# Counting edges over fifty ranges of destinations, and value products in groups of tiles

## The chip, the cores and the metric

The kernel runs on one core of a Trainium2 chip. The metric is the device time of one execution in microseconds (us), lower is better; the time before is 2749.73 us, the median of three runs.

## What is computed

Four graph layers follow each other on a graph of 1250 nodes with 512 features and 20000 edges (`src`, `dst`, sorted by `dst`). Only the first one and the preparation for all of them are touched:

```python
HW = h @ W
s = HW @ a[:OUT_F, 0]; t = HW @ a[OUT_F:, 0]
e = leaky_relu(s[row] + t[col], negative_slope=0.2)        # row = src, col = dst
att = segment_softmax(e, row)                              # max, exp, sum, divide
agg = segment_sum(att[:, None] * h[col], row)
out = silu(agg) @ base_w.T + einsum('nip,oip->no', basis(agg), spline_w)
```

The kernel does no gather. It first counts how many edges run between each pair of nodes, which gives a dense 1250 by 1250 matrix; every segment sum is then a dense product, with a mask made of the logarithm of the counts.

## The kernel before

Nodes are in ten tiles of 125 (`TP`), and edges in 160 chunks of 125 (`EC`). TensorE is `pe`, VectorE `dve`, ScalarE `act`, SyncE `sp`.

Counting. For each tile of destinations `d`, only the chunks that may hold such destinations are visited, in batches of four (`U`). A table of first batch and number of batches per tile is computed on the chip at the start (lines 919 to 949, with one product on TensorE, L1381). For a visit, VectorE writes two one-hot matrices, `one_src` (125 edges by 1250 sources, L954) and `one_dst` (125 edges by 125 destinations, L955), and TensorE adds their product into three banks (512, 512 and 226 columns, L1391). The first batch is written out, the others run in a loop of dynamic length (L966, L1431). Each tile reads its two table numbers into registers (L960, L961, and L1425 on TensorE). With this input it is 49 batches, so 196 visits. VectorE may be four visits ahead of TensorE (`hot_used`).

Between the batches TensorE does items. An item of a finished tile transposes up to four blocks of the counts (L1419), which ScalarE copies out (L628) and takes the logarithm of (L629). Three items `t` multiply the row `t` of the attention (L1410), and an item `s` computes `s` for all nodes in 40 products of one column each (L1414). ScalarE copies each tile's counts (L607). SyncE stores them, plain and transposed. The products L1385 before the counting make the vectors for `s` and `t`.

Attention of layer 0. VectorE, for each tile of rows: score and mask (`prepare`: L992, L993, L997), then `divide` (L982 to L986); ScalarE the exponential between them (L649); TensorE transposes the tile (`turn_p`, L1448), ScalarE places it (`place0`, L655), and `multiply0` makes 40 products of 125 columns (L1467), which `take0` copies (L659). `prepare(0)`, `prepare(1)` and `divide(0)` stand in this order. Three slots hold the tiles, and `prepare(t)` waits for the transpose of `t - 3`. Before it TensorE makes the products L1474.

Then comes the spline part (L1545), whose weights `pslot` SyncE loads three at a time after the counting, and whose basis functions ScalarE and VectorE compute ahead. The count matrix comes back from memory for it (`ct_in`, needed at the third step).

The order on each engine is that of the text, and every dependence between engines is a semaphore written by hand.

Of the kernel before, what the change touches and what calls it, by code (L numbers as in the profile page):

```python
# [18 lines left out]
BF16 = mybir.dt.bfloat16  # L19
# [13 lines left out]
U = 4  # L33
EB = EC // U
# [12 lines left out]
R1 = 4  # L47
NP = 1280
# [12 lines left out]
def shape_constants():  # L61

    freqs = np.zeros((64, 3), np.float32)
    freqs[:, 0] = np.tile(np.arange(1, 33, dtype=np.float32) * np.float32(TWO_PI / 16), 2)
    freqs[32:, 1] = 0.25
    freqs[32:, 2] = np.pi / 2
    feature = np.arange(F).reshape(FC, 128).T
    head_of = (feature[:, :, None] // C1 == np.arange(H1)).astype(np.float32)

    minus_centre = np.tile(3.5 - np.arange(8, dtype=np.float32), (128, 1))  # L70
    batch = np.tile(np.arange(EB, dtype=np.float32), T)[None]
    return {
        "ident": np.eye(128, dtype=np.float32), "freqs": freqs, "head_of": head_of,
        "minus_centre": minus_centre, "batch_first": batch - (EB - 1), "batch_end": batch + 1,
    }


def program(nc, a, out):

    ctx = ExitStack()  # L80
    with ctx:
# [10 lines left out]
        count_t_dram = scratch("count_t_dram", (T, TP, N))  # L92
# [33 lines left out]
        def column(n):  # L126
# [23 lines left out]
        table = sb("table", [1, 2 * T], I32)  # L150
# [8 lines left out]
        iota32 = PT[:, 0:N].bitcast(I32)  # L159
        iota16 = VH[:, 0:N // 2].bitcast(I16)  # L160
        one_src = oth[:, 0:U * N // 2].bitcast(BF16).rearrange("p (u n) -> p u n", u=U)
        one_dst = oth[:, 2500:2500 + U * TP // 2].bitcast(BF16).rearrange("p (u n) -> p u n", u=U)
        zero_bf = oth[:, 2800:2800 + 64].bitcast(BF16)
        ones_bf = oth[:, 3100:3102].bitcast(BF16)
        rows = oth[0:1, 3740:5000]
        edge_i = WS[:, 0:2 * EC].bitcast(I32)
        src_f = WS[:, 400:400 + EC]
        dst_f = WS[:, 600:600 + EC]
        ge_bf = WS[:, 800:800 + T * EC // 2].bitcast(BF16).rearrange("p (t k) -> p t k", t=T)
        in_tile = WS[:, 1600:1600 + T * EC // 2].bitcast(BF16).rearrange("p (t k) -> p t k", t=T)  # L170
        in_batch = WS[:, 2400:2400 + T * EB // 2].bitcast(BF16)
        u_wide = WS[:, 3200:3200 + FC * TP].rearrange("p (c k) -> p c k", c=FC)
        ct = [PT[:, N * i:N * (i + 1)] for i in range(R)]
        cb = [PT[:, N * (R + i):N * (R + i + 1)] for i in range(R)]
        t_row, t_row02 = QK[:, 0, :], QK[:, 1, :]
        pt0 = [WS[:, 2500 + N * i:2500 + N * (i + 1)].rearrange("p (j c) -> p j c", j=T) for i in range(2)]
# [36 lines left out]
        count_ps = [psA, psB]  # L213
# [7 lines left out]
        blocks_B = psB[:, 0:T * 128].rearrange("p (j c) -> p j c", c=128)  # L221


        tick = sem("tick")
        const_in, edges_in, batch_in, ident_in, x_in, xt_in = (
            sem(n) for n in ("const_in", "edges_in", "batch_in", "ident_in", "x_in", "xt_in"))
        iota_done, graph_dve, memb_sum, table_ready = sem("iota_done"), sem("graph_dve"), sem("memb_sum"), sem("table_ready")
        hot_ready = [sem(f"hot_ready{d}") for d in range(T)]
        hot_used = [sem(f"hot_used{d}") for d in range(T)]
        ct_counted, ct_copied, item_ready, item_taken, cb_copied = (  # L230
            sem(n) for n in ("ct_counted", "ct_copied", "item_ready", "item_taken", "cb_copied"))
        ct_out = [sem(f"ct_out{i}") for i in range(R)]
        cb_out = [sem(f"cb_out{i}") for i in range(R)]
# [41 lines left out]
        G1, A1 = T, T  # L275
        G3, A3 = T + N1, T + N1 // 2
# [16 lines left out]
        def rounds(d):  # L293

            return [(d, 0, 4), (d, 4, 8), (d, 8, T)]

        def side_items(d):

            return [("t", c) for c in range(len(COLS)) if d == 4 + c] + [("s", 0)] * (d == 7)

        def items_after_first_batch(d):

            return (rounds(d - 2)[2:] if d >= 2 else []) + side_items(d)

        def items_after_tile(d):

            return rounds(d - 1)[:2] if d >= 1 else []

        LAST_ITEMS = rounds(T - 2)[2:] + rounds(T - 1)
# [79 lines left out]
        def _(sp):  # L389
            sp.dma_start(edge_i[0:TP, :], a["edges"]).then_inc(edges_in, 16)  # L390
            sp.dma_start(rows[:, 0:T * EB], a["batch_first"]).then_inc(batch_in, 16)
            sp.dma_start(rows[:, T * EB:2 * T * EB], a["batch_end"]).then_inc(batch_in, 16)
# [17 lines left out]
            for d in range(T + 1):  # L410
                if d < T:
                    sp.wait_ge(ct_copied, d + 1)
                    rows_out(count_t_dram[d], ct[d % R], ct_out[d % R])
                if d >= 1:
                    e = d - 1
                    sp.wait_ge(cb_copied, 3 * d)
                    rows_out(count_dram[:, :, TP * e:TP * (e + 1)].rearrange("j p c -> p j c"),
                             cb[e % R].rearrange("p (j c) -> p j c", j=T), cb_out[e % R])
            for i in range(R):
                n = len(range(i, T, R))  # L420
                sp.wait_ge(ct_out[i], 32 * n)
                sp.wait_ge(cb_out[i], 32 * n)
            for i in range(3):
                sp.dma_start(pslot[i], a["spline_w"][i]).then_inc(w_in[i], 16)
# [5 lines left out]
            for t in range(T):  # L430
                sp.dma_start(M[0:112, t, :], count_t_dram[t][0:112]).then_inc(ct_in, 16)
                sp.dma_start(M[112:TP, t, :], count_t_dram[t][112:TP]).then_inc(ct_in, 16)
            for n in range(3, 2 * NB):
                sp.wait_ge(basis_used, n - 2)
# [149 lines left out]
        def _(pool):  # L584
            pool.iota(iota32[:, :], [[1, N]], base=0, channel_multiplier=0).then_inc(iota_done, 1)
# [12 lines left out]
        def _(act):  # L598
            act.dma_start(a_cols, a["L0_a"]).then_inc(w0_in, 16)
            act.dma_start(wslot[2], a["L0_WT"].rearrange("(c p) f -> p c f", p=128)).then_inc(w0_in, 16)  # L600
            act.dma_start(ident[:, :], a["ident"]).then_inc(ident_in, 16)

            def copy_counts(d):
                act.wait_ge(ct_counted, d + 1)
                if d >= R:
                    act.wait_ge(ct_out[d % R], 32 * (d // R))
                act.activation(ct[d % R][0:TP, :], count_ps[d % 2][0:TP, 0:N], ACT.Copy).then_inc(ct_copied, 1)  # L607
# [3 lines left out]
            def take_item(what):  # L611
# [5 lines left out]
                if what[0] == "t":  # L617
                    c0, w0 = COLS[what[1]]
                    act.activation(t_row[0:TP, c0:c0 + w0], bank[0:TP, 0:w0], ACT.Copy)
                    act.activation(t_row02[0:TP, c0:c0 + w0], bank[0:TP, 0:w0], ACT.Copy, scale=SLOPE).then_inc(item_taken, 1)  # L620
                elif what[0] == "s":
                    act.activation(s08[0:TP, :], bank[0:TP, 0:T], ACT.Copy, scale=1.0 - SLOPE).then_inc(item_taken, 1)
                else:
                    d, j0, j1 = what
                    blocks = bank[0:TP, 0:128 * (j1 - j0)].rearrange("p (j c) -> p j c", c=128)[:, :, 0:TP]
                    if d >= R and j0 == 0:
                        act.wait_ge(cb_out[d % R], 32 * (d // R))
# [1299 lines left out]
```

## Time and profile before

| | us |
|---|---|
| median of three runs (2749.22 to 2753.62) | 2749.73 |
| the profiled execution | 2754.73 |
| its span, first to last instruction | 2752.4 |
| start until the first count products | 16.8 |
| counting, until VectorE begins the attention scores | 157.6 |
| from there until the last value product of layer 0 | 117.9 |
| everything behind it | 2460.1 |

The profiled execution's time is its span and 2.3 us around it. The third to sixth number are stretches of the span; their bounds are in the chain of waits and in the timeline. The page lists for each engine its busy time and, in 40 slices of the span, its busy tenths. The counting lies in the first three slices. TensorE is busy 2658.4 us of the span (97%), VectorE 1594.6 (58%), ScalarE 1109.1 (40%).

### The profile page before, as it was taken

To read this page: it belongs to the slowest core of one execution; us is meant where nothing else is said; L and a number is where in the kernel's file an instruction comes from. 1 tells how busy PE (TensorE), PEld (TensorE's weight loads), DVE (VectorE), ACT (ScalarE), POOL (GpSimd) and SP (SyncE) were. 2 spreads that over 40 slices of the span, in tenths; PEclk is the share of its full clock that TensorE was granted. 3 is DMA by queue.
4 is the path that set the end of the run, shared out by engine and by line. 5 is a ranking of instruction groups with operands and counts; after the bars stand their busy time and mean duration, and the time that the engine had idled before them with its cause. 6 is when DMAs were issued, how large, how long until landed. Compare 5 with 4: busy or idle time off the path is not lost.

```text
span 2752.4 us, 39645 instructions
## 1 busy us (share of the span) xinstructions
PE 2658.4 (97%) x15785; PEld 1670.7 (61%) x15785; DVE 1594.6 (58%) x2637; ACT 1109.1 (40%) x1482; POOL 115.0 (4%) x95
## 2 busy tenths in 40 slices
PE   8989999998999799999999999999999999999998
PEld 5769544458977544666644666644566644566654
DVE  8674686637999544645445544454544554454553
ACT  2233454426988622544311544311534411444411
POOL 0000000001000001000010100010100010100010
PEclk9989999998999899999999999999999999999999
DMA  5243211101122302656502655602656601665702
GB/s 167 73 156 108 60 61 61 61 33 39 32 59 63 94 31 59 168 139 153 121 18 67 164 134 135 149 18 57 147 139 139 166 18 31 153 142 136 185 1 75
DMA packets 181131, 262.41 MB, mean 95 GB/s; under 512 B 27627, under 2 KB 130282, under 8 KB 178528
## 3 DMA queue, kind: packets, MB, share of 16 engines
q1 hardware_dynamic: 180141, 258.87, 36.4%
q8 instruction: 122, 2.00, 0.3%
q10 hardware_dynamic: 816, 1.12, 0.1%
q14 instruction: 52, 0.43, 0.1%
HBM read 225.49 MB, written 34.44 MB: 94 GB/s over the span
## 4 chain that ended last, share of the span: by engine, by line
PE 89%; DVE 4%; ACT 3%; issue 3%; DMA 1%; DVEq 0%; SPq 0%; ACTq 0%
PE psA L1761 12%; PE psC L1778 7%; PE psB L1805 7%; PE psB L1798 5%; PE psB L1778 5%; PE psD L1734 5%; PE psC L1734 5%; PE psB L1545 3%; PE psA L1545 3%; PE psC L1872 2%; PE psB L1593 2%; PE psD L1872 2%; PE psC L1545 2%; PE psD L1545 2%; PE psB L1391 2%
## 5 line engine op out<-in xcount | busy, mean ns | idle before, releaser
L855 ACT ACTIVATE MP<-MP,cols 125x1250 f32<-125x1250 f32 x160 | 214.1, 1338 | 426.3 <-DVE cols L1277 426.3
L1778 PE MATMUL psC<-MP 32*128 32x320 f32 (+1 forms) x1280 | 371.7, 439 | 6.6 <-DVE MP L1289 6.6
L1778 PE MATMUL psD<-MP 32*128 32x320 f32 (+1 forms) x1280 | 371.7, 439 | 0.0
L1778 PE MATMUL psB<-MP 32*128 32x290 f32 (+3 forms) x2560 | 371.7, 429 | 0.0
L1778 PEld LDWEIGHTS psB<-MP 32*128 32x128 f32 (+1 forms) x2560 | 293.3, 187 | 12.0 <-issue 0.3
L1289 DVE STREAM_TRANSPOSE MP<-MP 128x1280 f32<-128x1280 f32 x160 | 241.4, 1509 | 60.6 <-PE psB L1778 60.6
L1778 PEld LDWEIGHTS psC<-MP 32*128 32x128 f32 (+1 forms) x1280 | 234.2, 188 | 53.5 <-issue 19.6
L1277 DVE CUSTOM_DVE_ANT_0 MP<-psA,OT 125x1250 f32<-125x1250 f32 x107 | 156.2, 1460 | 182.6 <-PE psA L1761 177.5
L860 ACT ACTIVATE MP<-MP,cols 125x1250 f32<-125x1250 f32 x160 | 214.0, 1338 | 89.7 <-DVE cols L1282 89.7
L1778 PEld LDWEIGHTS psD<-MP 32*128 32x128 f32 (+1 forms) x1280 | 234.2, 188 | 0.0
L1805 PE MATMUL psB<-XT,WS 128*128 128x512 f32 (+1 forms) x576 | 216.3, 518 | 4.0 <-ACT MP L850 4.0
L1761 PE MATMUL psA<-QK 128*125 128x512 f32 (+1 forms) x480 | 184.0, 518 | 4.9 <-DVE cols L1277 2.6
L1761 PE MATMUL psA<-MP 128*125 128x512 f32 (+1 forms) x480 | 184.4, 519 | 3.3 <-DVE cols L1277 3.0
L595 POOL TENSOR_TENSOR X<-X,bias 125x512 f32<-125x512 f32 x80 | 100.1, 1271 | 1942.1 <-DVE MP L1241 1219.5
L1805 PEld LDWEIGHTS psB<-XT,WS 128*128 128x128 f32 x576 | 105.9, 189 | 86.7 <-issue 79.7
L1798 PEld LDWEIGHTS psB<-WS,XT 128*128 128x128 f32 (+1 forms) x1280 | 149.7, 189 | 12.8 <-issue 12.3
L1798 PE MATMUL psB<-WS,XT 128*128 128x128 f32 (+1 forms) x1280 | 155.9, 277 | 0.0
L834 ACT ACTIVATE cols<-moments,eps 125x1 f32<-125x1 f32 x90 | 26.5, 295 | 309.1 <-DVE moments L1224 309.1
L1761 PEld LDWEIGHTS psA<-QK 128*125 128x125 f32 x480 | 86.2, 187 | 105.5 <-issue 96.9
L1734 PE MATMUL psC<-WS,OT 128*125 128x512 f32 x320 | 144.6, 594 | 4.1 <-DVE OT L1310 4.1
L1761 PEld LDWEIGHTS psA<-MP 128*125 128x125 f32 x480 | 85.1, 187 | 100.5 <-issue 94.4
L1734 PE MATMUL psD<-WS,OT 128*125 128x512 f32 x320 | 143.9, 592 | 0.0
(310 smaller groups left out, 4463.3 us busy)
## 6 DMA issues: line engine op xcount, KB each, us to landing
OT<-mask_dram SPq DMA_DIRECT2D x107, 546.9 KB
MP<-mask_dram SPq DMA_DIRECT2D x53, 546.9 KB
MP<-value_dram SPq DMA_DIRECT2D x192, 128.0 KB, 4.5
MP<-in_spline_w SPq DMA_DIRECT2D x18, 1024.0 KB, 5.0
MP<-value_dram SPq DMA_DIRECT2D x64, 256.0 KB, 7.4
WS<-in_m_w SPq DMA_DIRECT2D x8, 1024.0 KB, 9.6
OT<-mask_dram SPq DMA_DIRECT2D x107, 63.5 KB
value_dram<-VH SPq DMA_DIRECT2D x48, 128.0 KB, 2.9
```

The costliest lines, as they stand in the source:

```text
L595: pool.tensor_tensor(X[0:TP, t, :], X[0:TP, t, :], bias3[0:TP, :], ALU.add).then_inc(bias3_added, 1)
L855: act.activation(p, p, ACT.Exp, bias=own(shift2, i), scale=-1.0, accum_out=own(den2, i)).then_inc(exped, 1)
L860: act.activation(p, p, ACT.Copy, scale=own(inv2, i)).then_inc(prob_ready, 1)
L1277: dve.tensor_tensor_reduce(strip_p[i % 2][0:TP, 0:N], psA[0:TP, 0:N], mask_slot[i % 3][0:TP, :], -1.0, NO_ROW, ALU.add, ALU.min, own(shift ...
L1289: dve.transpose(turned_at(n, t), strip_p[i % 2].rearrange("p (c x) -> p c x", x=128)).then_inc(turned, 1)
L1545: mm = pe.matmul(bank, basis[n % 3][:, c, TP * i:TP * (i + 1)], pslot[n % 3][:, c, :], start=(k == 0 and c == 0), stop=(k == NB - 1 and c ...
L1734: mm = pe.matmul(acc[t % 2][0:TP, :], tile_of(OT, f, t), w[:, f, :], start=(f == 0), stop=(f == FC - 1))
L1761: mm = pe.matmul(psA[0:TP, c0:c0 + w0], q[:, TP * t:TP * (t + 1)], k[:, c0:c0 + w0], start=True, stop=True)
L1778: mm = pe.matmul(strip_ps[a_][:, 0:T * w], values4[32 * a_:32 * a_ + rows, block, :], p_t[32 * a_:32 * a_ + rows, :, c, 32 * k:32 * k + w] ...
L1798: mm = pe.matmul(piece_ps[0:nodes.stop - nodes.start, DH * k:DH * (k + 1)], XT[:, f, nodes], wslot[2][:, f, DH * h:DH * (h + 1)], start=(f ...
L1805: mm = pe.matmul(piece_ps[:, 0:w0], wslot[s][:, f, DH * (h + 1):DH * (h + 2)], XT[:, f, c0:c0 + w0], start=(f == 0), stop=(f == FC - 1))
L1872: mm = pe.matmul(acc[k % 2][:, 0:w0], wslot[1][:, f, 128 * o:128 * (o + 1)], XT[:, f, c0:c0 + w0], start=(f == 0), stop=(f == FC - 1))
```

## The change

A window is now 25 destinations (`DW`), so there are 50. Sources are folded: node `s` becomes part `s // 250` and remainder `s % 250`. The key of an edge is part times 2048 plus destination. One one-hot has 250 columns (remainder), the other 125 (five parts by 25 destinations), and one product of 250 columns makes a window's counts. A window has three visits written out (`head`, two windows of buffers) and a loop of one or more visits with one buffer (`loop_src`, `loop_key`). With this input a window touches 4 or 5 chunks: 208 visits, of which 58 in loops. Behind each of the 150 written-out visits TensorE makes two products of 256 columns whose result nobody reads.

The table (first chunk, number of extra visits, sum of the extras before) is 150 numbers, computed on 80 and 50 partitions with seven small TensorE operations. It is read into registers 30 numbers at a time, on VectorE and on TensorE, at every tenth window. One number per window and engine is still checked at run time.

Two windows make a pair (500 columns, three banks in turn). Each pair is copied once, and its four blocks are transposed in one item after the next pair. The item `s` is gone: `u_wide` gets a 128th column, so the items `t` deliver `s` as a row, which goes through memory into a column. `ident` is loaded ahead of the weights.

`multiply0` works on groups of 1, 2, 4 and 3 tiles (125, 250, 500, 375 columns), one feature block at a time, with `turn_p` between the blocks. `divide(0)` moves between `raw(1)` and `masked(1)`. Two of the three first spline weights are loaded only after the last value product, and the count matrix comes back in 50 pieces and not in 20.

```diff
+GROUPS0 = ((0, 1), (1, 3), (3, 7), (7, T))
+TURNS0 = {1: (1,), 2: (2,), 4: (3,), 5: (4,), 6: (5,), 7: (6,), 8: (7,), 9: (8,), 10: (9,)}
@@ sync
-            for i in range(3):
-                sp.dma_start(pslot[i], a["spline_w"][i]).then_inc(w_in[i], 16)
+            sp.dma_start(pslot[0], a["spline_w"][0]).then_inc(w_in[0], 16)
...
+            for n in range(1, 2 * NB):
+                if n == 1:
+                    sp.wait_ge(acc_ready, A1)
@@ vector, counting
-                dve.tensor_scalar(one_src[0:TP, u, :], iota16[0:TP, :], src_f[0:TP, bass.ds(chunk, 1)], None, ALU.is_equal)
-                dve.tensor_scalar(one_dst[0:TP, u, :], iota16[0:TP, TP * d:TP * (d + 1)], dst_f[0:TP, bass.ds(chunk, 1)], None,
-                                  ALU.is_equal).then_inc(hot_ready[d], 1)
+                dve.tensor_scalar(src_slot, iota16[0:TP, :], src_q[0:TP, bass.ds(chunk, 1)], None, ALU.is_equal)
+                return dve.tensor_scalar(key_slot, key16[0:TP, :], float(DW * w), edge_key[0:TP, bass.ds(chunk, 1)], ALU.add, ALU.is_equal)
+            for w in range(WINDOWS):
+                if w % LOADED == 0:
+                    _, loaded = nc.values_load_multi_w_load_instructions(table[0:1, 3 * w:3 * (w + LOADED)], engines=[mybir.EngineType.DVE])
+                chunk, extras, before = loaded[3 * (w % LOADED):3 * (w % LOADED) + 3]
...
+                head(w, 0, chunk)
+                with dve.Fori(0, extras) as r:
+                    dve.wait_ge(loop_used, before + r + 1)
...
+                    one_hot(w, b, loop_src[0:TP, :], loop_key[0:TP, 0:TP]).then_inc(loop_ready, 1)
+                for k in range(1, HEADS_W):
...
+                    head(w, k, b)
@@ tensor, counting
+            def count_head(w, k):
+                pe.wait_ge(head_ready, HEADS_W * w + k + 1)
+                bank = bank_A[w // 2 % 3][0:TP, QW * (w % 2):QW * (w % 2 + 1)]
+                pe.matmul(bank, head_key[0:TP, w % 2, k, 0:TP], head_src[0:TP, w % 2, k, :],
+                          start=(k == 0), stop=(k == HEADS_W - 1)).then_inc(head_used, 1)
+                for _ in range(2):
+                    pe.matmul(warm_ps[:, 0:256], warm_f[:, 0:128], warm_f[:, 0:256], start=True, stop=True)
@@ vector, attention
-            prepare(0)
-            prepare(1)
-            for t in range(T):
+            raw(0)
+            masked(0)
+            raw(1)
+            divide(0)
+            masked(1)
+            raw(2)
+            masked(2)
+            for t in range(1, T):
@@ tensor, value products
-            for t in range(T + 1):
-                if t < T:
+            turn_p(0)
+            for k in range(A1):
+                multiply0(k)
+                for t in TURNS0.get(k, ()):
                     turn_p(t)
-                if t >= 1:
-                    multiply0(t - 1)
```

## Rows read from the trace of the kernel before

**Rows 1.** The page: granted clock in 40 slices, chain by engine
```profile
PEclk9989999998999899999999999999999999999999
...
PE 89%; DVE 4%; ACT 3%; issue 3%; DMA 1%; DVEq 0%; SPq 0%; ACTq 0%
```
**Rows 2.** Stretches: us, busy of each engine, clock, DMA share, GB/s
```profile
28.50:167.40 138.90, 138.00 (x752) 93.07 (x753) 113.01 (x366) 37.55 (x65) 0.00 (x0) 0.95 0.34 98
...
292.30:463.40 171.10, 171.10 (x400) 74.73 (x399) 135.38 (x92) 89.51 (x48) 0.00 (x0) 1.00 0.16 56
```
**Rows 3.** Chain of waits, counting: start, us, engine and line
```profile
9.91 6.92 PE psD L1385 x32
...
55.00 0.44 PE psC L1419 x4
55.44 2.13 PE psB L1391 x12
...
70.69 3.70 PE psD L1410 x8
...
119.93 13.08 PE psD L1414 x80
```
**Rows 4.** Timeline, VectorE: start, duration, line, operation, shapes
```profile
12.70 0.16 DVE L942 TENSOR_SCALAR OT<-OT 1x10 f32<-1x10 f32 x1
...
12.89 0.16 DVE L944 TENSOR_TENSOR OT<-OT 1x10 f32<-1x10 f32 x1
...
23.45 0.54 DVE L954 TENSOR_SCALAR OT<-VH,WS 125x1250 bf16<-125x1250 int16 x1
23.90 0.25 DVE L955 TENSOR_SCALAR OT<-VH,WS 125x125 bf16<-125x125 int16 x1
24.07 0.54 DVE L954 TENSOR_SCALAR OT<-VH,WS 125x1250 bf16<-125x1250 int16 x1
```
**Rows 5.** Waits from 15 to 170 us: total, times, longest
```profile
DVE OT L954 <- PE psB L1391: 19.3, 10, 13.4
```
**Rows 6.** Lines of VectorE's sequencer: ns min/median/max, first and last start
```profile
L954 DVEq FUSED_REGOPS  x2: 57/66/75, 15.2 to 15.5; - x2
...
L966 DVEq MOVE  x1: 50/50/50, 16.2 to 16.2; - x1
...
L960 DVEq TENSOR_LOAD <-table x10: 300/304/549, 13.6 to 155.1; - x10
```
**Rows 7.** Chain of waits, two table numbers read one after the other
```profile
26.22 0.32 DVEq L960
...
26.86 0.30 DVEq L961
```
**Rows 8.** Stretch of the one-column products, columns as in rows 2
```profile
120.00:133.00 13.00, 13.00 (x81) 13.00 (x82) 0.92 (x4) 0.65 (x2) 0.00 (x0) 0.66 0.23 63
```
**Rows 9.** Timeline: a logarithm of the counts, the first scores, two later ones
```profile
170.07 0.70 ACT L629 ACTIVATE MP<-psD,tiny 125x500 f32<-125x500 f32 x1
...
174.43 1.52 DVE L992 SCALAR_TENSOR_TENSOR MP<-QK,cols 125x1250 f32<-125x1250 f32 x1 [6.85 <-ACT MP L629]
...
190.12 1.51 DVE L992 SCALAR_TENSOR_TENSOR MP<-QK,cols 125x1250 f32<-125x1250 f32 x1
...
195.74 1.52 DVE L992 SCALAR_TENSOR_TENSOR MP<-QK,cols 125x1250 f32<-125x1250 f32 x1
```
**Rows 10.** Chain of waits, value products and spline products
```profile
190.26 2.46 PE psB L1448 x10
...
213.23 1.09 PE psB L1448 x10
214.32 8.93 PE psC L1467 x80
...
302.64 3.43 PE psC L1545 x8
```
**Rows 11.** The page: loads of the spline weights, KB, us to landing
```profile
MP<-in_spline_w SPq DMA_DIRECT2D x18, 1024.0 KB, 5.0
```

More of the change, by code:

```diff
@@ L32 @@
 EC = E // TP
-U = 4
-EB = EC // U
+PARTS, QW = 5, N // 5
+DW = TP // PARTS
+WINDOWS = N // DW
+PAIRS = WINDOWS // 2
+HEADS_W = 3
+PAD = 4
+LOADED = 10
+ER = EC // 2
+KEY = 2048
 BIG = 1e30
@@ L167, in program @@
[L167 to L174, printed above, removed]
+        iota32 = PT[:, 7000:7000 + QW].bitcast(I32)
@@ L958, in _ @@
[L958 to L971 removed]
+            dve.wait_ge(graph_dve, 17)
@@ new lines, in _ @@
+            dve.tensor_scalar(part_f[0:TP, :], src_f[0:TP, :], float(QW), None, ALU.is_ge).then_inc(graph_dve, 1)
+            dve.wait_ge(table_turned, 1)
+            dve.tensor_reduce(first, psC[0:WINDOWS, 0:EC], AX_X, ALU.min).then_inc(graph_dve, 1)
+            dve.tensor_reduce(end, psC[0:WINDOWS, EC:2 * EC], AX_X, ALU.max).then_inc(graph_dve, 1)
+            dve.wait_ge(graph_dve, 20)
+            dve.tensor_scalar(first, first, 200.0, float(EC - 1), ALU.add, ALU.min).then_inc(graph_dve, 1)
@@ new lines, in _ @@
+            dve.scalar_tensor_tensor(part_f[0:TP, :], src_f[0:TP, :], 2.0 * QW, part_f[0:TP, :], ALU.is_ge, ALU.add).then_inc(graph_dve, 1)
+            dve.wait_ge(graph_dve, 22)
+            dve.tensor_tensor(spare, end, first, ALU.subtract).then_inc(graph_dve, 1)
+            dve.scalar_tensor_tensor(part_f[0:TP, :], src_f[0:TP, :], 3.0 * QW, part_f[0:TP, :], ALU.is_ge, ALU.add).then_inc(graph_dve, 1)
+            dve.wait_ge(graph_dve, 24)
+            dve.tensor_scalar(extra, spare, -float(HEADS_W), 1.0, ALU.add, ALU.max).then_inc(graph_dve, 1)
@@ L1377, in _ @@
         def _(pe):
[L1378 to L1381 removed]
+            pe.sem_inc(loop_used, 1)
+            pe.wait_ge(ident_in, 16)
+            pe.wait_ge(graph_dve, 15)
+            for k in range(4):
+                mm = pe.transpose(psC[0:WINDOWS, ER * k:ER * (k + 1)], holds[:, k, :], ident[0:ER, 0:ER])
+            mm.then_inc(table_turned, 1)
+            pe.wait_ge(graph_dve, 25)
+            each = psC[0:1, 2 * EC:2 * EC + 3 * WINDOWS].rearrange("p (w k) -> p k w", k=3)
+            pe.matmul(each[:, 0, :], first, ident[0:WINDOWS, 0:WINDOWS], start=True, stop=True)
+            pe.matmul(each[:, 1, :], extra, ident[0:WINDOWS, 0:WINDOWS], start=True, stop=True)
+            pe.matmul(each[:, 2, :], extra, window[0:WINDOWS, WINDOWS + 4:], start=True, stop=True).then_inc(table_turned, 1)
             pe.wait_ge(w0_in, 32)
@@ L1386, in _ @@
             mm.then_inc(u_ready, 1)
-            pe.wait_ge(table_ready, 2)
-            def count(d, u, first):
-                for c, w in COLS:
-                    mm = pe.matmul(count_ps[d % 2][0:TP, c:c + w], one_dst[0:TP, u, :], one_src[0:TP, u, c:c + w], start=first, stop=False)
-                return mm
+            pe.wait_ge(table_ready, 1)
             item = [0]
@@ new lines, in _ @@
+            for w in range(WINDOWS):
+                if w % 2 == 0 and w >= 6:
+                    pe.wait_ge(ct_copied, w // 2 - 2)
+                if w % LOADED == 0:
+                    _, loaded = nc.values_load_multi_w_load_instructions(table[0:1, 3 * w:3 * (w + LOADED)], engines=[mybir.EngineType.PE])
+                _, extras, before = loaded[3 * (w % LOADED):3 * (w % LOADED) + 3]
+                before = nc.s_assert_within(before, 0, EC * WINDOWS)
+                extras = nc.s_assert_within(extras, 1, EC, skip_runtime_bounds_check_because="the table holds 1 to EC as extra")
+                count_head(w, 0)
+                with pe.Fori(0, extras) as r:
+                    pe.wait_ge(loop_ready, before + r + 1)
+                    bank = bank_A[w // 2 % 3][0:TP, QW * (w % 2):QW * (w % 2 + 1)]
+                    pe.matmul(bank, loop_key[0:TP, 0:TP], loop_src[0:TP, :], start=False, stop=False).then_inc(loop_used, 1)
+                for k in range(1, HEADS_W):
+                    count_head(w, k)
+                if w % 2:
+                    for what in items_after(w // 2):
+                        do_item(what)
@@ L1443, in turn_p @@
+            do_item(("b", PAIRS - 1))
             def turn_p(i):
```

387 lines of the change are left out of this document (193 added, 194 removed).

## The prediction

> **What bounds the kernel now.** I read the page first, then the chain of waits, then each engine's work by stretches, then the timeline of the counting. The chain is TensorE for 89% of the span, at a granted clock near full in most slices [rows 1]. So a saving counts where it shortens TensorE's chain. In the stretches, TensorE has work of some kind all through the counting and through the spline part [rows 2]. The last one, 171.10 us without a gap, shows that what ends earlier in front moves the rest forward by as much.
>
> In the counting, "busy" hides two limits. VectorE starts one visit's two one-hots every 0.62 us (23.45 to 24.07) [rows 4]; four visits of TensorE, 5000 columns, take 2.13 us or 0.53 each [rows 3], so VectorE is the slower one while the loop runs. Against that VectorE waits for TensorE where the items stand; most of 19.3 us is one wait of 13.4 [rows 5], and that is the 13.08 us of one-column products [rows 3]. From the end of L1385 (9.91 + 6.92 = 16.8 [rows 3]), where the count products begin, to VectorE's first score (174.4 [rows 9]) it is 157.6 us.
>
> **Start.** TensorE now does the table's small operations ahead of L1385. VectorE's chain to them is some twenty dependent short operations; such a step costs 0.19 us (12.70 to 12.89) [rows 4], and the longer ones about 0.3. With the load of the edges as before I get the seventh TensorE operation ready at 10.8 us, against 9.91 for the start of L1385 now, and these 32 products still take 6.92 us [rows 3]. The table is written at about 11.4. TensorE's first visit then starts at 17.8 us, 1.0 later than now. Loading the identity first also lies in this.
>
> **A window of the counting.** A start-to-start time of 0.455 us for 1250 elements and 0.165 for 125 [rows 4] gives 0.13 us fixed and 0.26 ns an element, so 0.195 us for 250 elements. The key operation has a second arithmetic step that no such row shows. Bounds: 0.165 us as now, or 0.30 if it runs at a quarter of the speed per element. I take 0.165, since shape and types are the same. One visit is 0.36 us, and 208 visits in 50 windows are 1.50 us a window.
>
> The sequencer could be slower. It issued eight such operations, with their register work, between 15.2 and 16.2 us, up to the set-up of the loop [rows 6]: 0.25 us a visit. Three written-out visits with their waits are 0.8 us, the loop with its set-up and branch 0.6, and the check of one number 0.25. That is 1.7 us, above the 1.50 of the engine. I take 1.75, with bounds of 1.50 (all of it hidden) and 2.3 (no overlap at the loop's edges).
>
> TensorE in a window: a written-out visit has 250 + 256 + 256 = 762 columns, at 0.426 ns each [rows 3] 0.325 us; three are 0.97 us. The loops add 1.16 x 0.107 = 0.12, and two of a pair's four transposes 0.22 [rows 3]. With 1.3 us TensorE is below VectorE, so the unused products cost nothing while VectorE needs 1.75; without this cover they would cost 150 x 0.218 = 33 us. As five visits or so are prepared when TensorE begins, 48.8 windows x 1.75 = 85.4 us remain.
>
> **What is added to it.**
> - Reading 30 numbers. The trace shows only single numbers: 0.30 us for the load [rows 6], 0.64 from one to the next with its check [rows 7]. Bounds for 30 at once: 0.3 us, if it is one trip, and 30 x 0.33 = 9.9, if it is a trip each. No row is near; I take 3 us, between the two. The operations in VectorE's queue cover 0.7, and the first of the five reads lies beside L1385: 4 x 2.3 = 9.2 us.
> - Eight windows have a second loop visit, which waits for TensorE to release the one buffer. I estimate 0.4 us each, from the product's 0.1 and the two handovers: 3.2 us.
> - Three items `t` at 3.70 us [rows 3], of which VectorE's lead of about 1.8 us covers half: 5.7 us. The item `s` (13.08) is gone, its column rides with `t`. The way of `s` through memory has 14 pairs of time.
> - The clock is low at first, as now: 1.5 us.
> - The end: the last pair is copied, transposed, copied and put through the logarithm: 2.9 us, by 0.70 us for a ScalarE operation of 500 columns [rows 9].
>
> Sum: 85.4 + 9.2 + 3.2 + 5.7 + 1.5 + 2.9 = 107.9, so VectorE's first score stands at 17.8 + 107.9 = 125.7 us and not at 174.4. Gain 48.7 us. Three banks and three slots for the pairs leave ScalarE and the stores 10 us for each, and ScalarE needs 1.9 of the 3.5 us of a pair.
>
> **Attention and value products.** Now they take 117.9 us (174.4 to 292.3). VectorE needs 5.62 us a tile (190.12 to 195.74) [rows 9]. With `divide(0)` moved up, the first transposes start 8.6 us after the first score and not 15.8 (190.26 less 174.43 [rows 9, 10]). But TensorE then waits for VectorE: I followed each step through, with 1.09 us for a tile's transposes, 0.223 us for a product of 125 columns (8.93 for 40, two rows each) and 0.858 for one of 512 (3.43 for four) [rows 10], so 0.42 for 250, 0.84 for 500 and 0.63 for 375. Tile by tile the products of one group cover the preparation of the next. At the start ScalarE places tile 0 only behind the exponential of tile 1, and the clock is low; ahead of the group of four TensorE waits 1.3 us for the last placement. The last value product ends 110.5 us after the first score. Gain 7.4 us. The grouping alone is worth 160 x few ns = 5 us of it.
>
> The two spline weights that load later are issued at the last value product, land in 5.0 us [rows 11], and are first needed 17.2 us later (20 products of 0.858). The 50 pieces of the counts, issued by SyncE at an estimated 0.5 us each, are ahead of them in SyncE's order, but run beside 50 us of products. Both cost nothing; without that cover it would be 5 us and 25 us.
>
> **Sum.** 2752.4 - 48.7 - 7.4 = 2696.3 us of span, 2698.6 with the 2.3 around it. The profiled execution is 5.0 us above the median of the three runs, so I say 2694 us.
>
> **Two rules of the skill.** The Trainium skill (Runtime: NRT & Kernel Launch, Instruction fetch mechanics) says that loading registers costs some 200 ns per register even in bulk; that is told for loads from HBM, and here they come from SBUF. As an estimate by it, 30 registers would be 6 us, and the time 2706. The trace's single load of 300 ns [rows 6] doesn't decide it. The same skill (VectorE: DVE Perf Modes, the TRN2 errata) says that a fixed cost is paid per instruction and advises tiles of at least 512 elements. This speaks against 250 and 125; the trace agrees with its 0.13 us, but here the short ones replace longer ones at nearly the same number (416 for 392), so they still gain.
>
> **Rivals.**
> - The sequencer is the limit: 2.3 us a window, +27 us, 2721. For it: operations four times shorter than before between the same branches. Against it: rows 6. Chance 0.12.
> - Each number of a read is a trip of its own, 0.33 us: 4 x (9.9 - 0.7) and 3.5 at the start are 40.3 in place of 9.2, so 2725. Chance 0.12.
> - The unused products don't hold the clock. In the one-column products the granted clock was 0.66 of full, though TensorE was never idle [rows 8]. At 1.2 GHz a visit is 0.635 us, a window 2.6, the items `t` 7.4: the first score at 173, so only 9 us gained, 2741. Against it: 762 columns per visit keep the array in use for over 70% of the time. Chance 0.05.
> - VectorE's short operations run at one element a step: 0.3 us more per visit, 2743. Against it: L955 does not. Chance 0.02.
> - Slower than before: each of the 30 numbers costs the full 0.64 us of a single one [rows 7], 19.2 us a read on VectorE. Four times 18.5, and 12.8 at the start, are 86.8 in place of 9.2: 2771 us. It decides from 0.50 us a number on, where 150 of them eat the whole gain. Against it: most checks are left out. Chance 0.04.
> - The change does as it says, with the sum above: 0.65.
>
> **Range.** The forecast's own bounds: 12 us down with 1.50 us a window, 10 with reads of 0.3 us and 4 with cheaper waits give 2668. Upward the first two rivals end at 2725, and some of both is possible, 2738. So 2668 to 2738. A measurement of this kernel tells 0.2% (5.5 us) from no change. Faster by more than that 0.95, within it 0.01, slower 0.04.
>
> **What would show it.** Right: VectorE's first score at 115 to 140 us; one-hots of 250 elements starting 0.195 us before the next operation; reads of 30 numbers at 1 to 5 us; TensorE waiting for VectorE in the counting; clock at 0.9 or more there; 110 us from there to the last value product; the same 171 us behind it. Wrong: windows of over 2.3 us, a clock of 0.5, long waits of VectorE for TensorE, or a wait for `pslot` in the spline part.

## The result and the profile after

The changed kernel takes 2733.74 us (median of four runs, 2731.95 to 2740.45), the kernel before 2751.68 beside it (2749.22 to 2756.74): ratio 0.9931, 95% interval 0.9913 to 0.9949. It is faster by 18 us, where 56 were forecast, and 2734 lies inside the range of 2668 to 2738. The profiled execution took 2740.45 us with a span of 2738.6. A second trace of the same kernel (the run `again`, below) has a span of 2729.7; its counting is 1 us longer, and what separates the two spans lies behind 2000 us, where nothing was changed. So traces are compared by two milestones: VectorE's first score, and the first spline product. One of the eight executions of `again` took 5207.22 us at a lower clock and is left out of its median.

The page of the changed kernel, its span, clock and chain [rows 1]:

```profile
span 2738.6 us, 38466 instructions
...
PEclk8989999999999899999999999999999999999999
...
PE 86%; DVE 4%; issue 4%; ACT 3%; SPq 2%; DMA 2%; DVEq 0%; ACTq 0%
```

Against [rows 1], "issue" has grown from 3% to 4%, DMA from 1% to 2%, and SyncE from nothing to 2%. The growth lies in the counting. The chain of waits there, with the value products that follow (columns as in [rows 3]):

```profile
14.71 14.20 SPq L410
...
34.42 2.93 SPq L417
37.39 12.75 DMA count_t_dram<-MP
50.22 0.59 ACT MP L628
...
53.05 6.87 issue
...
106.14 6.83 issue
...
161.85 1.52 DVE MP L1034
...
174.35 4.34 PE psC L1524 x20
...
272.51 2.58 PE psA L1602 x6
```

The first score stands at 161.85 us. It was 174.43 [rows 9] and was forecast at 125.7, so the counting gained 12.6 us and not 48.7. From there to the first spline product it is 272.51 - 161.85 = 110.7 us, where 110.5 were forecast. The span is 42.3 us over the forecast of 2696.3. Of these, 36.2 lie in the counting. Another 6.0 lie behind the first spline product: that part, whose work is unchanged, takes 2466.1 us here, against 2460.1 before and 2456.0 in `again`. It differs as much among the runs below (2449 to 2466 us where nothing in front of it disturbs it), so a few microseconds between two spans prove nothing by themselves. The error to be explained lies in the counting, and there the chain names two suspects at once: a store that landed at 50.2, and twice some 7 us in which an engine waits for its own sequencer.

The waits from 15 to 160 us (total, times, longest) [rows 5]:

```profile
PEld psA L1473 <- DVE OT L992: 28.2, 56, 7.3
DVE OT L991 <- PE psA L1490: 27.6, 16, 11.6
DVE OT L991 <- issue: 21.2, 7, 7.8
ACT MP L628 <- DMA count_t_dram<-MP: 18.6, 1, 18.6
```

ScalarE's copy of the fourth pair waits once, 18.6 us, for the store of the first pair, whose slot it reuses. VectorE waits 21.2 us for its sequencer. The lines of the reads of 30 numbers, VectorE's and TensorE's (ns min/median/max, first and last start) [rows 6]:

```profile
L1001 DVEq TENSOR_LOAD <-WS x5: 2314/2570/7753, 10.8 to 135.6; - x5
...
L1482 PEldq TENSOR_LOAD <-WS x5: 2582/2877/7729, 15.2 to 136.1; - x5
```

On both engines the reads for windows 0, 20 and 40 last 2.3 to 2.9 us, and those for windows 10 and 30 last 7.1 to 7.8.

The loop itself does what was forecast. ScalarE's timeline where no read, second loop visit or item stands in between, and VectorE's two one-hots of a visit [rows 4]:

```profile
99.31 0.59 ACT L628 ACTIVATE MP<-psA 125x500 f32<-125x500 f32 x1 [2.18 <-PE psA L1473]
...
102.93 0.59 ACT L628 ACTIVATE MP<-psA 125x500 f32<-125x500 f32 x1 [1.81 <-PE psA L1473]
...
106.55 0.59 ACT L628 ACTIVATE MP<-psA 125x500 f32<-125x500 f32 x1 [1.81 <-PE psA L1473]
```

```profile
40.05 0.29 DVE L991 TENSOR_SCALAR OT<-VH,WS 125x250 bf16<-125x250 int16 x1
40.25 0.25 DVE L992 TENSOR_SCALAR OT<-VH,WS 125x125 bf16<-125x125 int16 x1
40.41 0.28 DVE L991 TENSOR_SCALAR OT<-VH,WS 125x250 bf16<-125x250 int16 x1
```

A pair of windows takes 3.62 us, 1.81 each (forecast 1.75). The one of 250 elements starts 0.20 us before the next operation (0.195), the one with the second arithmetic step 0.16 (0.165).

Three stretches of the changed kernel (columns as in [rows 2]): the wait for the store, the second long read, and 171.10 us of the spline part:

```profile
31.60:50.20 18.60, 9.17 (x49) 5.37 (x49) 6.80 (x32) 0.02 (x1) 0.00 (x0) 0.86 0.63 173
106.10:114.00 7.90, 1.07 (x10) 0.77 (x7) 0.29 (x3) 1.74 (x3) 0.00 (x0) 0.75 0.16 48
292.30:463.40 171.10, 171.10 (x400) 74.82 (x399) 124.93 (x88) 81.11 (x44) 0.00 (x0) 1.00 0.17 60
```

In the first two TensorE, VectorE and ScalarE are each idle for about half of the time or more; no engine's work is the limit there. The third is full, as before [rows 2].

Why the store is late shows in SyncE's timeline, here of the kernel **before**:

```profile
13.93 0.33 SPq L399 DMA_DIRECT2D X<-in_x  x1
14.30 14.23 SPq L400 DMA_DIRECT2D bv_all<-in_b_skip  x1
28.57 1.12 SPq L401 DMA_DIRECT2D bias<-in_L_b  x1
29.74 3.29 SPq L402 DMA_DIRECT2D condT<-in_noise  x1
33.08 1.79 SPq L404 DMA_DIRECT2D WS<-in_W_gatT  x1
34.91 0.50 SPq L407 DMA_DIRECT2D count_t_dram<-MP  x1
```

SyncE was held 14.2 us at one issue, right behind the 2.5 MB of `x`, and issued the first store at 34.9 us. The kernel before did not feel it. The changed one copies its first pair at 23.1 us:

```profile
23.08 0.59 ACT L628 ACTIVATE MP<-psA 125x500 f32<-125x500 f32 x1 [2.32 <-PE psA L1473]
```

SyncE begins to issue that pair's store at 34.4, and the store lands at 50.2. So of the 26.5 us between the copied pair (23.7) and the landing, 10.7 are the late issue, and 15.8 the issue and the transfer themselves. The long row of SyncE stood in the trace of before to be read.

### The profile page after: what moved, and what is told of

Same layout as the page of the kernel before. It is cut to its first block, busy times and chain, and to the rows that moved or that the text cites. A ratio compares the mean times of both kernels' runs of the same rounds, so it can differ in the third digit from the quotient of the medians.

```text
span 2738.6 us, 38466 instructions
## 1 busy us (share of the span) xinstructions
PE 2600.5 (95%) x15124; PEld 1601.5 (58%) x15124; DVE 1556.2 (57%) x2662; ACT 1111.2 (41%) x1492; POOL 113.2 (4%) x96
## 4 chain that ended last, share of the span: by engine, by line
PE 86%; DVE 4%; issue 4%; ACT 3%; SPq 2%; DMA 2%; DVEq 0%; ACTq 0%
PE psA L1818 12%; PE psC L1835 7%; PE psB L1862 7%; PE psB L1855 5%; PE psB L1835 5%; PE psD L1791 5%; PE psC L1791 5%; PE psB L1602 3%; PE psA L1602 3%; PE psC L1929 2%; PE psB L1650 2%; PE psD L1929 2%; PE psC L1602 2%; PE psD L1602 2%; PE psC L1524 2%
## 5 line engine op out<-in xcount | busy, mean ns | idle before, releaser
L1818 PE MATMUL psA<-MP 128*125 128x512 f32 (+1 forms) x480 | 190.3, 532 | 10.8 <-DVE cols L1326 10.6
L1855 PEld LDWEIGHTS psB<-WS,XT 128*128 128x128 f32 (+1 forms) x1280 | 149.8, 189 | 12.6 <-issue 12.3
L865 ACT ACTIVATE cols<-moments,eps 125x1 f32<-125x1 f32 x90 | 26.5, 295 | 309.1 <-DVE moments L1273 309.1
## 6 DMA issues: line engine op xcount, KB each, us to landing
WS<-in_m_w SPq DMA_DIRECT2D x8, 1024.0 KB, 10.9
```

Source lines behind the costliest of these rows:

```text
L1818: mm = pe.matmul(psA[0:TP, c0:c0 + w0], q[:, TP * t:TP * (t + 1)], k[:, c0:c0 + w0], start=True, stop=True)
L1855: mm = pe.matmul(piece_ps[0:nodes.stop - nodes.start, DH * k:DH * (k + 1)], XT[:, f, nodes], wslot[2][:, f, DH * h:DH * (h + 1)], start=(f ...
```

## The experiments

The theory at this point: long reads, the late store and the loop's second visits make the 36 us. The rivals are told with each run. "First score" is the start of VectorE's first score. Every ratio is against the kernel before on the same chip.

**again: the changed kernel once more.** No edit.

> The changed kernel as it is, for a second trace. Of the five reads of 30 table numbers, the first trace has three at 2.3 to 2.9 us (windows 0, 20, 40) and two at 7.1 to 7.8 us (windows 10 and 30). Theory A (the place of the numbers in memory: 120 bytes from one group to the next, so every second group starts 8 bytes off a multiple of 16) expects the same two slow ones again, in every execution. Rival B (transfers that pass at that moment) expects other lengths or other windows. Theory S (SyncE is still issuing the bias loads of 14.2, 1.9 and 2.8 us when the first pairs are ready, so ScalarE waits 18.6 us for the stores of pair 0) expects that wait again within 2 us. The last block of layer 3 was 6 us longer in the first trace than before the change; I expect that to be gone, and 2730 to 2736 us.

Measured: 2732.58 us, ratio 0.9928 (0.9906 to 0.9951), first score 163.0, first spline product 273.7. The same two windows have the long reads (8.8 and 7.2 us on VectorE), and ScalarE waits 20.5 us for the store. Both recur, so they belong to the kernel. The runs below are compared with this trace.

**table16: the place of the table numbers.** The 30 numbers of each group start at a multiple of 16 bytes. In the changed kernel they follow each other directly, 120 bytes a group, so the groups of windows 10 and 30 start 8 bytes beside one.

```diff
-        table = WS[0:1, 2500:2500 + 3 * WINDOWS].bitcast(I32)
+        table = WS[0:1, 2500:2500 + 32 * WINDOWS // LOADED].bitcast(I32)
...
-                    _, loaded = nc.values_load_multi_w_load_instructions(table[0:1, 3 * w:3 * (w + LOADED)], engines=[mybir.EngineType.PE])
+                    _, loaded = nc.values_load_multi_w_load_instructions(table[0:1, 32 * w // LOADED:32 * w // LOADED + 3 * LOADED], engines=[mybir.EngineType.PE])
```

> Only the table's layout is changed: each group of 30 numbers starts at a multiple of 128 bytes behind byte 10000, so at a multiple of 16 bytes. Theory A: all five reads take 2.3 to 2.9 us on both engines; the read at window 30 gives back 4.7 us and up to 2 more of low clock, that at window 10 4.8 us of TensorE's; 9 to 11 us faster than the changed kernel. Rival B: the two reads stay at 7 us and the time stays.

Measured: 2724.18 us, ratio 0.9898 (0.9869 to 0.9928). First score 153.8, 9.2 us earlier. VectorE's line of the reads:

```profile
L1001 DVEq TENSOR_LOAD <-WS x5: 2312/2324/3236, 10.9 to 127.8; - x5
```

No read is long any more; the longest takes 3.2 us. The groups now lie 128 bytes apart, so this could still be the spacing; the next run takes that apart.

**table8: the same spacing, each group 8 bytes further.** The edit of table16 with 2502 in place of 2500.

> The edit: the five groups of table numbers lie 128 bytes apart as in the run table16, but each starts 8 bytes past a multiple of 16. Theory A (the place of the first number decides: 2.3 to 3.2 us for 30 numbers at a multiple of 16, 7 to 9 us elsewhere): all five reads of VectorE and all five of TensorE's sequencer last 7 to 9 us, also that of window 0, which was 2.3 to 2.6 us in every run so far; the first one-hots then begin some 5 us later, and the first score comes at 176 to 186 us (before the change 174, the changed kernel 162 to 163, of whose reads two of five are long: three more long reads of some 5 us each are 15, part of it beside other waits), the time 2738 to 2755 us. Theory B (the spacing of the groups, or which window they belong to, and not the place in 16 bytes, made table16 fast): the reads stay at 2.3 to 3.2 us and the first score at 152 to 156 us.

Measured: 2750.09 us, ratio 0.9977 (0.9957 to 0.9997): the gain of the change is nearly gone. First score 173.0, a little before what was expected (176 to 186). All ten reads are long:

```profile
L1001 DVEq TENSOR_LOAD <-WS x5: 7093/7164/7509, 10.8 to 142.1; - x5
...
L1482 PEldq TENSOR_LOAD <-WS x5: 7404/7565/7753, 14.7 to 142.7; - x5
```

Theory A holds and B falls. With the same numbers, the same count and the same spacing, 8 bytes cost 19.2 us at the first score (173.0 - 153.8), 3.8 us a group. In the changed kernel the short groups lie 240 bytes apart, so a multiple of 32 bytes is not needed.

**biaslate: three broadcast loads behind the stores.** `b_skip`, `L2_b` and `noise` are issued behind the loop of the count stores and not ahead of it.

```diff
-            sp.dma_start(bv_all[0:TP, :], a["b_skip"].partition_broadcast(TP)).then_inc(bias_in, 16)
...
             for p in range(PAIRS + 2):
...
+            sp.dma_start(bv_all[0:TP, :], a["b_skip"].partition_broadcast(TP)).then_inc(bias_in, 16)
...
```

> Only the three broadcast loads of the biases and the noise move on SyncE, from ahead of the count stores to behind them. Theory S: the first store is issued at about 24 us and not at 34.4, the wait of 18.6 us for it falls to under 3, and the kernel is 14 to 16 us faster than the changed kernel. Rival Q (not the issue but the transfers already queued, 2.5 MB of x and 1 MB of W_gat behind 2.5 MB of xT, hold the stores back): the first store lands only at 40 us or later, and the gain is 5 to 9 us.

Measured: 2724.11 us, ratio 0.9898 (0.9866 to 0.993), first score 158.1, 4.9 earlier. SyncE's timeline:

```profile
14.99 0.33 SPq L409 DMA_DIRECT2D X<-in_x  x1
18.95 10.59 SPq L411 DMA_DIRECT2D WS<-in_W_gatT  x1
29.57 3.81 SPq L414 DMA_DIRECT2D count_t_dram<-MP  x1
```

The long issue is not that of the broadcast. The next load in line, an ordinary one, is held too, for 10.6 us and until the same time, 29.5 us. What holds it is not shown. From 15 to 29.5 us the DMA engines move 113 GB/s, which is some 1.6 MB, so SyncE may come free when most of the 2.5 MB of `x` are out; no run varied what was queued.

The first store is issued at 29.6 us, not at the 24 of theory S, and the wait for it is 13.6 us and not under 3. It lands at 45.0, 15.4 us after the start of its issue, about as long as in the changed kernel (15.8). The numbers of rival Q fit, or nearly (landing at 40 or later, gain of 5 to 9 us: it is 4.9 at the first score and 8.5 by the medians). So the late issue is only one part of the late landing, and the length of the transfer the other; that queued loads make it long, as Q says, was not tested by itself.

**ring8: more slots for the first pairs.** The first eight pairs have a buffer each, so none waits for a store; the later ones share three as before. Not printed here are the buffers themselves and a wait of VectorE for the five added stores ahead of the first score.

```diff
-                if p >= R:
-                    act.wait_ge(ct_out[p % R], 32 * (p // R))
+                if p >= 8:
+                    act.wait_ge(ct_out[ct_slot(p)], 32 * (1 + (p - 8) // R))
```

> Only the number of buffers for the copied counts of the first pairs is raised from 3 to 8, SyncE stays as it is. Both S and Q say that ScalarE then doesn't wait for a store before pair 8: the store of pair 0 must only land by about 50 us, as it did. 14 to 17 us faster than the changed kernel. If the stores of counts then pile up and the wait only moves to pair 8, the gain is under 8 us.

Measured: 2719.52 us, ratio 0.9883 (0.984 to 0.9926), first score 152.1, 10.9 earlier. ScalarE no longer waits for a store. The copies of the fourth and fifth pair, in `again` and then in ring8:

```profile
51.32 0.59 ACT L628 ACTIVATE MP<-psA 125x500 f32<-125x500 f32 x1 [20.53 <-DMA count_t_dram<-MP]
...
53.78 0.62 ACT L628 ACTIVATE MP<-psA 125x500 f32<-125x500 f32 x1
```

```profile
34.32 0.59 ACT L635 ACTIVATE MP<-psA 125x500 f32<-125x500 f32 x1 [3.30 <-PE psA L1481]
...
40.68 0.59 ACT L635 ACTIVATE MP<-psA 125x500 f32<-125x500 f32 x1 [0.57 <-PE psA L1481]
```

The gain is less than the wait of 20.5 us and less than the 14 to 17 expected, because the wait had covered other work. The fourth pair waits 3.3 us for its own products. The fifth takes 6.36 us and not 2.46: its item `t` had run during the wait, which gives back 3.9. The sixth, with the long read of window 10 (now 8.7 us), takes 14.8 us and not 12.8, another 2.0.

**all3: the three edits together.**

> The three edits together: table groups at multiples of 16 bytes, bias loads behind the count stores, 8 buffers for the first pairs. If each removes its own wait, the first score, at 161.9 to 163.0 us in the changed kernel, comes at 141 to 145 us: 9.2 less for the table, 10.9 less for the buffers (measured one at a time), and nothing more for the bias loads, whose wait the buffers hide. 2712 to 2716 us, so 38 to 42 us faster than before the change. The rest to my forecast (first score at 125.7 us) is then the windows themselves. If the table's reads only filled time in which ScalarE waited for the store anyway, the gain of the two is under 16 us and the first score stays above 146 us.

Measured: 2710.16 us (2709.01 to 2711.41), ratio 0.9855 (0.9838 to 0.9871), first score 142.0, first spline product 252.4. The first score is as expected, the time 2 us below. The waits of the counting, and two stretches of it:

```profile
DVE OT L998 <- PE psA L1498: 15.0, 14, 2.9
...
DVE OT L998 <- issue: 13.2, 7, 3.8
```

```profile
60.00:100.00 40.00, 31.87 (x207) 21.37 (x207) 29.68 (x138) 14.44 (x26) 0.00 (x0) 0.96 0.32 89
100.00:142.00 42.00, 35.20 (x247) 25.06 (x245) 33.08 (x156) 18.48 (x33) 0.00 (x0) 0.96 0.41 121
```

This beats both kernels: 1.5% under the one before, where the change alone gives 0.7%. Of the 37.3 us between `again` and the forecast (163.0 - 125.7) the two causes held 21.0. That is near the 20.1 of table16 and ring8 alone (9.2 + 10.9); the 4.9 of biaslate don't come on top, since they are part of the same wait.

**moreloop: one more visit of the loop in each window.** It adds an empty second or third loop visit, so that its price can be read from 50 of them.

```diff
-  dve.tensor_scalar(extra, spare, -float(HEADS_W), 1.0, ALU.add, ALU.max)
+  dve.tensor_scalar(extra, spare, 1.0 - float(HEADS_W), 2.0, ALU.add, ALU.max)
```

> Every window gets one more loop visit, of a chunk that holds none of its destinations, so 258 visits and 108 in loops; the counts stay the same. It prices one further loop visit with its single buffer. Theory L (the second visit of a loop waits until TensorE has released the one buffer, in a round trip of VectorE and TensorE): 1.0 to 1.4 us each, as the pairs with such a window are 1.0 to 1.4 us longer (4.6 to 5.0 against 3.6 us); the 50 visits make the first score 50 to 65 us later, less what is hidden in the wait for the store: 205 to 228 us. My forecast had 0.4 us each on top of 0.36, so 0.76: first score at 195 to 201 us.

Measured: 2809.9 us in its one execution, first score 238.5, 75.5 later than `again`: 1.5 us for each of the 50 visits, above what either side expected (first score at 228 at most). A stretch of it:

```profile
60.00:110.00 50.00, 35.08 (x139) 21.96 (x137) 22.04 (x101) 9.70 (x17) 0.00 (x0) 0.60 0.17 51
```

TensorE and VectorE take turns: the loop has one buffer, and VectorE is busy for only 22 of 50 us. At a clock of 0.60 TensorE's turns take longer, so 1.5 is probably too much for the eight second visits of the changed kernel, where the clock is 0.90 from 60 to 106 us. Their price is read from all3, in the next section.

**ungroup: value products tile by tile, in the new order.**

```diff
-GROUPS0 = ((0, 1), (1, 3), (3, 7), (7, T))
+GROUPS0 = tuple((t, t + 1) for t in range(T))
```

The transposes now stand one block into each tile's products, and three buffers serve the transposed tiles in turn.

> The value products are made tile by tile again (125 columns, 40 products a tile), with the changed kernel's order of divide(0) and of transposes between the blocks. The time from the first score to the last value product was 117.9 us before and 110.7 in the changed kernel; the forecast split these 7.2 into 5 for the width and 2 for the order. So 115 to 116 us in the trace, and 4 to 6 us slower than the changed kernel. If the gain is all of the order, it stays at 111.

Measured: 2753.08 us, ratio 1.0002 (0.999 to 1.0014), first score 163.4. That is some 20 us slower than the changed kernel, where 4 to 6 were expected. The products start on the spline at 283.0, so the stage takes 119.6 us and not 110.7: the groups are worth 8.9 us of it. It is also 1.7 us more than the 117.9 before the change, so in this arrangement the new order brings nothing without the groups. The chain then holds something new:

```profile
237.00 3.29 DMA mask_dram<-MP
...
291.33 0.96 SPq L448
292.34 13.11 DMA MP<-in_spline_w
...
305.58 12.50 PE psA L1602 x24
```

SyncE issues the 50 pieces of the counts at 1.0 us each, starts on them some 20 us later than in `again`, and is done at 292.3. Only then come the late spline weights, which land after 13.1 us. TensorE waits 5.3 us for them, and the first 24 products behind that wait take 12.50 us in place of 10.30. By 445 us TensorE is 16.9 us behind `again` (445.12 against 428.18). Of the 23.6 us between the spans, the other 6.7 come later, in stages that are the same.

**nowarm: without the unused products.**

```diff
-                for _ in range(2):
-                    pe.matmul(warm_ps[:, 0:256], warm_f[:, 0:128], warm_f[:, 0:256], start=True, stop=True)
```

> The two unused products behind each written-out visit are left out, nothing else. The forecast says that TensorE has 0.5 us a window to spare with them, so leaving them out saves nothing where VectorE is the limit. Theory C (they hold the granted clock): without them the clock in the counting falls to the lower of its levels, transposes and items t take twice as long, and the products L1531 as well; 4 to 15 us slower than the changed kernel. Rival (they only lengthen TensorE's answers to VectorE): the loop's round trip gets shorter by 0.2 us a window and more, and the kernel is 3 to 10 us faster.

Measured: 2733.74 us, ratio 0.9939 (0.9922 to 0.9957), first score 165.6, 2.6 later than `again`. One stretch without the products, and the same of `again`:

```profile
100.00:140.00 40.00, 30.07 (x96) 17.59 (x96) 27.20 (x126) 12.61 (x23) 0.00 (x0) 0.50 0.40 112
```

```profile
100.00:140.00 40.00, 27.72 (x181) 18.91 (x178) 26.07 (x122) 13.94 (x24) 0.00 (x0) 0.87 0.40 114
```

The products hold the clock: 0.87 of 2.4 GHz, against 0.50, the lower level of 1.2 GHz. The time does not show it: neither the loss of 4 to 15 us that theory C expected nor the gain of 3 to 10 of its rival came, and the intervals overlap.

**all3_repeat and all3_nowarm: the same question where VectorE waits for less.** The first is all3 unchanged, the second all3 with the edit of nowarm.

> The kernel all3 once more, as the partner of the run without unused products beside it: 2707 to 2714 us, first score at 140 to 144 us.

> The edit: all3 without the two unused products behind each visit. In the changed kernel their removal showed in the granted clock (0.83, 0.60 and 0.50 in the stretches of the counting against 0.80 to 0.93) and not in the time (2.6 us later at the first score, within what repeats differ by), but there the counting also waited for a store and for long reads. Theory C (the products hold the clock, and where VectorE no longer waits for other things the slower TensorE shows): first score at 145 to 155 us, time 2713 to 2722 us. Theory D (TensorE's slower products fit under VectorE's 1.8 us per window at either clock, so the unused products bring nothing but cost nothing): first score at 140 to 144 us, time within 3 us of all3, and the clock low all the same. If the clock stays above 0.9 without them, both fall.

Measured: all3_repeat 2710.63 us (ratio 0.9854, 0.9826 to 0.9882), first score 142.8. all3_nowarm 2729.76 (0.9908, 0.9885 to 0.9931), first score 143.1, at this clock:

```profile
60.00:100.00 40.00, 34.09 (x111) 20.68 (x111) 29.64 (x138) 14.69 (x28) 0.00 (x0) 0.57 0.31 85
100.00:142.00 42.00, 36.61 (x122) 22.39 (x120) 32.97 (x156) 17.31 (x31) 0.00 (x0) 0.50 0.41 119
```

In the counting theory D holds: the low clock costs 0.3 us there. Yet the kernel is 19 us slower by the medians. Of the 12.5 us between the spans only 1.2 have come by the first spline product (254.4 against 253.2); the rest comes in stages whose code is the same. So the slower time that theory C expected came without its mechanism, and it is beyond its 2722. Where it comes from stays open. In nowarm the same edit left the part behind the first spline product at 2455.5 us, as in `again` (2456.0); in all3_nowarm that part takes 2466.4, as it did in the first trace of the changed kernel (2466.1), which has the products. So a lasting effect of the missing products is not shown.

## Why the prediction was wrong, step by step

- **The start**: 17.8 us forecast. TensorE's first visit came at 19.0. The small products were done at 10.4 (forecast 10.8), but L1441 then waited 1.8 us for the load of its weights, a wait that has no term of its own in the forecast, and began at 12.2. Off by 1.2.
- **A window**: 1.75 us forecast, 1.81 measured; over 48 windows 2.9 us. The steps under it (0.195 and 0.165 us, no price for the second arithmetic step) are right, and the sequencer rival (2.3 us) falls.
- **"Three banks and three slots for the pairs leave ScalarE and the stores 10 us for each"**: this is the step that failed. It took a store's time from its place in the loop and never asked when SyncE could issue the first one, nor how long it would then take. The issue came at 34.4 us, with SyncE held at an earlier one, and the store landed at 50.2, 26.5 us behind the copied pair where the forecast allowed 10. Cost: a wait of 18.6 us, of which 10.9 were to be had by itself (ring8); the rest had covered other work.
- **"I take 3 us" for a read of 30 numbers**: the term was right for six of the ten reads (2.3 to 2.9 us) and wrong for four (7.1 to 7.8). It assumed one price, but there are two, and the place in memory chooses. Cost 9.2 us (table16). The rival of 0.33 us a number came nearer for the long reads than the forecast did. The Trainium skill (Runtime: NRT & Kernel Launch, Instruction fetch mechanics) gives some 200 ns a register, for loads from HBM. These reads from SBUF lie on both sides of it: 77 to 96 ns a number at a multiple of 16 bytes in the changed kernel (2.31 and 2.88 us for 30), 236 to 258 beside one (7.09 us in table8, 7.75 here). The Trainium skill (VectorE: DVE Perf Modes, the TRN2 errata) says that each VectorE operation on SBUF pays a fixed cost, and advises at least 512 elements. The trace has the fixed part, 0.16 us for 125 elements and 0.20 for 250, and the forecast had it as well.
- **The second loop visit at "0.4 us each"**: mis-sized. In all3, five pairs whose only addition is such a visit are 1.0 to 1.5 us longer than 3.62, 1.2 on average, so eight are 9.8 us and not 3.2. The handover of the one buffer between VectorE and TensorE was priced too low.
- **The items `t`**: 5.7 us for three forecast; in all3 the two pairs with nothing else beside one take 6.36, 2.7 more each, so 8.1 for three. The third has only 226 columns, which neither the forecast nor this sum takes into account; it stands in one pair with a read, and the two can't be told apart.
- **What is left**: all3 needs 142.0 - 125.7 = 16.3 us more than forecast. 1.2 is the start, 2.9 the window rate, 6.6 the loop visits, 2.4 the items. What is left of the pairs with its four later reads, 11.3 us, stands against 9.2 for the reads, another 2.1. That is 15.2; 1.1 is not assigned. The split between the reads and the third item is an estimate, the sum of both is measured.
- **Attention and value products**: 110.5 us forecast, 110.7 measured, first transposes 8.7 us behind the first score, forecast 8.6. That the sum is so near is in part luck. "The grouping alone is worth 160 x few ns = 5 us" was too low by ungroup's 8.9 us. The 2.4 us left for the order were too high: by the same run it brings nothing. One reason stands in the trace of before. The "not 15.8 (190.26 less 174.43)" took the transposes of the second tile for the first ones, which began only 10.3 us behind the first score:

```profile
184.74 2.43 PE L1448 MATMUL psB<-ident_sb,MP 125*125 125x125 f32 x10 [4.54 <-DVE MP L986]
```

- **The 50 pieces "at an estimated 0.5 us each" and the late spline weights "cost nothing"**: the result is right, the margin was not. A piece takes 1.0 us to issue (50.6 us in all), and the last ends at 268.5, 4 us before the last value product. The run ungroup takes that cover away: a wait of 5.3 us, near the 5 forecast for the weights, and 2.2 of slower products behind it.
- **The unused products**: that they hold the clock is right (0.87 to 0.96 against 0.50 to 0.57). That they cost nothing is right as well: in the counting their removal moved the first score by 2.6 us (nowarm) and 0.3 (all3_nowarm), where two traces of one kernel differ by 1.2, so neither they nor the clock were the limit.
- **The rivals**: none of them is the cause. Those nearest in time (2721, 2725, 2741 and 2743) rest on other mechanisms: windows of 2.3 us (1.81 measured), every number a trip of its own (six of ten reads were short), a clock that is not held, and operations at one element a step (0.20 us measured). The late store was in no rival. That 2734 lies inside the range is luck: its upper end was made of costs that did not come, with "some of both is possible" on top.

## What to carry to other kernels

When a change makes a stage faster, look up when the first transfer of that stage can be issued, and not only how long it takes: read the issuing engine's own timeline of the kernel before, up to the time at which the new stage wants it. The long issue row was there, and it cost nothing only because no one needed SyncE. A removed wait gives back less than its length (10.9 of 20.5 us here), since other work had run beneath it. Lay out tables that sequencers read in bulk so that each group starts at a multiple of 16 bytes, and put a price on a queue's issues from rows before calling work behind them hidden.

## What the runs showed of the hardware

- A bulk read of 30 numbers from SBUF into registers lasts 2.3 to 3.8 us where the group starts at a multiple of 16 bytes and 7.1 to 9.1 where it starts 8 bytes beside one, on VectorE's sequencer and on TensorE's alike. Other places were not tried. What lengthens some reads within each kind (3.7 us in all3, 9.1 in ring8) is not known.
- The next issue behind 2.5 MB of queued load held SyncE for 14.2 us, and for 10.6 when it was another and later one; both ended at 29 to 29.5 us. What holds it is not shown.
- The first store behind that load landed 15.4 to 16.5 us after the start of its issue, whether that came at 29.6 us or at 34.4 to 35.1.
- Two unused products of 256 columns behind each product of 250 held the granted clock at 0.87 to 0.96 from 60 to 142 us, where it was 0.50 to 0.63 without them, and the counting took the same time within 3 us. In moreloop, where TensorE and VectorE wait for each other more often, it was 0.60 with them in place.
